# Routing weights of a mixture of experts spread to the partitions by DMA, from 16 copies in DRAM, instead of by matmul

### Which function is being tuned?

```python
def _L1_ffn_ref(hidden_states, gate_w, gate_bias, We_gate, We_up, We_down, Ws_gate, Ws_up, Ws_down):
    ...
    tidx, tw = _gate(x, gate_w, gate_bias)
    T = x.shape[0]
    w_dense = jnp.zeros((T, E), tw.dtype).at[jnp.arange(T)[:, None], tidx].add(tw)

    def body(acc, ws):
        wg, wu, wdn, cw = ws
        hmid = jax.nn.silu(x @ wg) * (x @ wu)
        return (acc + cw[:, None] * (hmid @ wdn), None)
    y, _ = jax.lax.scan(body, jnp.zeros_like(x), (We_gate, We_up, We_down, w_dense.T))
    y = y.reshape(b, s, h)
    shared = jax.nn.silu(hidden_states @ Ws_gate) * (hidden_states @ Ws_up) @ Ws_down
    return y + shared
```

### What does the change do?

The spreading matmul and its matrix are taken out. The turned weights (fp32, 64 experts x 512 tokens) are written by four DMAs to a DRAM buffer `CWD` that holds each row 16 times; when all have landed, two DMAs per pair of experts read their rows back into 64 partitions each of one of four slots `CW`, partition p from copy p mod 16. All of these are issued by the sync engine's queue, which now also stores the finished chunk between them. The silu is written in place in PSUM; VectorE multiplies first by the weight, then by up. Gate and up have three PSUM banks each, where they had two, and gate of a unit waits for the product three units before it. The step that split the weights in two fp16 parts is gone, and the weights are turned after unit 30 instead of 32. The logits and their exp move from unit 13 to 14.

```diff
--- before.py
+++ after.py
@@ -47,10 +47,12 @@
-PREP = {"stats": 4, "variance": 5, "rstd": 6, "normalise": 8, "turn": 11, "low": 12, "logits": 13,
-        "exp": 13, "turn_exp": 16, "sigmoid": 17, "pairs": 18, "fours": 19, "groups": 20, "compare": 21, "rank": 22,
-        "reach": 23, "best": 24, "replace": 25, "chosen": 26, "sum": 27, "weights": 28, "parts": 29,
-        "turn_weights": UNITS - 1}
+PREP = {"stats": 4, "variance": 5, "rstd": 6, "normalise": 8, "turn": 11, "low": 12, "logits": 14,
+        "exp": 14, "turn_exp": 16, "sigmoid": 17, "pairs": 18, "fours": 19, "groups": 20, "compare": 21, "rank": 22,
+        "reach": 23, "best": 24, "replace": 25, "chosen": 26, "sum": 27, "weights": 28,
+        "turn_weights": 30}
+SLOTS = 4
+COPIES = 16
@@ -100,8 +102,8 @@
         CB = sb("CB", [P, 256], BF16)
-        SEL = sb("SEL", [P, PAIRS * 128 + 128], F16)
-        CWT = sb("CWT", [P, CHUNK], F16)
+        CWB = sb("CWB", [P, SLOTS * CHUNK])
+        CWD = nc.dram_tensor("CWD", (CHUNKS * NE, COPIES, CHUNK), F32).ap()
         IDR = sb("IDR", [P, P], F32R)
@@ -140,7 +142,6 @@
         causal = CB[:, 128:256]
-        ident_h = SEL[:, PAIRS * 128:PAIRS * 128 + 128]
@@ -159,8 +160,8 @@
         ld_x = [sem(f"ld_x{q}") for q in range(4)]
-        ld_w, ld_vec, ld_bias, ld_cf, ld_cb, ld_sel, ld_wd = (
-            sem(n) for n in ("ld_w", "ld_vec", "ld_bias", "ld_cf", "ld_cb", "ld_sel", "ld_wd"))
+        ld_w, ld_vec, ld_bias, ld_cf, ld_cb, ld_wd = (
+            sem(n) for n in ("ld_w", "ld_vec", "ld_bias", "ld_cf", "ld_cb", "ld_wd"))
         ld_gu = sem("ld_gu")
@@ -195,8 +196,10 @@
         wd_hi, wd_lo = sem("wd_hi"), sem("wd_lo")
-        e_gate, e_up, e_cw, e_silu, e_act, e_prod, e_hi, e_lo, e_down = (
-            sem(n) for n in ("e_gate", "e_up", "e_cw", "e_silu", "e_act", "e_prod", "e_hi", "e_lo", "e_down"))
+        cw_out = sem("cw_out")
+        ld_cw = [sem(f"ld_cw{k}") for k in range(SLOTS)]
+        e_gate, e_up, e_silu, e_act, e_prod, e_hi, e_lo, e_down = (
+            sem(n) for n in ("e_gate", "e_up", "e_silu", "e_act", "e_prod", "e_hi", "e_lo", "e_down"))
         y_cp, y_tr, x4_done, stored = (sem(n) for n in ("y_cp", "y_tr", "x4_done", "stored"))
@@ -234,16 +237,16 @@
-        CWS = US[:, :].bitcast(F16)
-        PAH = PA[:, 0:256].bitcast(F16)
+        CWT = VP[:, 1024:1280]
+        CW = [CWB[:, k * CHUNK:(k + 1) * CHUNK] for k in range(SLOTS)]
         SIL = [BUF[:, p * 512:(p + 1) * 512] for p in range(2)]
+        SHARED = BUF[:, 2560:3072]
         PRF = [BUF[:, 1024 + p * 512:1536 + p * 512] for p in range(3)]
...
         YNC, TURN = ROT[:, 0:512], ROT[:, 512:1024]
-        EG = [PS[:, 0:512], PS[:, 512:1024]]
-        EU = [PS[:, 1024:1536], PT[:, 0:512]]
-        EC = [PT[:, 512:1024], PT[:, 1024:1536]]
+        EG = [PS[:, k * 512:(k + 1) * 512] for k in range(3)]
+        EU = [PT[:, k * 512:(k + 1) * 512] for k in range(3)]
         BNC, MEAN, VAR, SPREAD, RSC = (LN3[:, a:b] for a, b in ((0, 24), (24, 28), (28, 32), (32, 36), (36, 40)))
@@ -277,7 +280,6 @@
             sp.dma_start(GUW[:, :], gu.rearrange("p k m -> p (k m)")).then_inc(ld_gu, 16)
-            sp.dma_start(SEL[:, :], cf16).then_inc(ld_sel, 16)
             sp.dma_start(WD[:, :], wd.rearrange("p k m -> p (k m)")).then_inc(ld_wd, 16)
@@ -296,11 +298,35 @@
-            with sp.Fori(0, CHUNKS) as c:
+            def store(c):
                 sp.wait_ge(x4_done, c + 2)
...
                              ).then_inc(stored, 16)
+
+            def spread_weights(c, ahead):
+                sp.wait_ge(g_cwt, c + 1)
+                rows = CWD[bass.ds(c * NE, NE), :, :].rearrange("e n (r k t) -> k r e n t", k=2, t=P)
+                for k in range(2):
+                    for r in range(2):
+                        sp.dma_start(rows[k][r], CWT[k * NE:(k + 1) * NE, r * P:(r + 1) * P].unsqueeze(1)
+                                     .broadcast_to([NE, COPIES, P])).then_inc(cw_out, 16)
+                sp.wait_ge(cw_out, 64 * (c + 1))
+                for u in range(PAIRS):
+                    if not begins(c) or u >= SLOTS:
+                        sp.wait_ge(e_act, c * PAIRS + u - SLOTS + 1)
+                    for k in range(2):
+                        sp.dma_start(CW[u % SLOTS][k * FF:(k + 1) * FF, :],
+                                     CWD[bass.ds(c * NE + 2 * u + k, 1), :, :].rearrange("o n t -> (o n) t")
+                                     .unsqueeze(0).broadcast_to([FF // COPIES, COPIES, CHUNK])
+                                     ).then_inc(ld_cw[u % SLOTS], 16)
+                    if ahead and u == 9:
+                        store(c - 1)
+
+            spread_weights(0, False)
+            with sp.Fori(1, CHUNKS) as c:
+                spread_weights(c, True)
+            store(CHUNKS - 1)
             sp.wait_ge(stored, 16 * CHUNKS)
@@ -596,15 +622,13 @@
                 if not begins(c):
-                    act.wait_ge(e_cw, PAIRS * c)
-                s.activation(CWT[:, :], PAH[:, 0:CHUNK], ACT.Copy).then_inc(g_cwt, 1)
+                    act.wait_ge(cw_out, 64 * c)
+                s.activation(CWT, PA[:, 0:256], ACT.Copy).then_inc(g_cwt, 1)
...
                 act.wait_ge(e_gate, n + 1)
-                if not (begins(c) and u < 2):
-                    act.wait_ge(e_prod, n if u == 0 else n - 1)
-                s.activation(SIL[u % 2], EG[u % 2], ACT.Silu).then_inc(e_silu, 1)
+                s.activation(EG[u % 3] if u < PAIRS else SHARED, EG[u % 3], ACT.Silu).then_inc(e_silu, 1)
@@ -1003,9 +1027,9 @@
                 pe.wait_ge(g_cw, c + 1)
-                for t in range(4):
+                for t in range(2):
                     cols = slice(t * 128, (t + 1) * 128)
-                    ins = nc.tensor.transpose(PAH[:, cols], CWS[:, cols], ident_h)
+                    ins = nc.tensor.transpose(PA[:, cols], YNC[:, 256 + t * 128:256 + (t + 1) * 128], ident)
                 ins.then_inc(g_cwtr, 1)
@@ -1013,31 +1037,12 @@
                 cols = ncols(c, CHUNK)
-                if not (begins(c) and u < 2):
-                    pe.wait_ge(e_silu, n if u == 0 else n - 1)
-                three(EG[u % 2], GUH[:, at:at + 128], GUL[:, at:at + 128], YHI[:, cols], YLO[:, cols],
+                if not (begins(c) and u < 3):
+                    pe.wait_ge(e_prod, n - 2)
+                three(EG[u % 3], GUH[:, at:at + 128], GUL[:, at:at + 128], YHI[:, cols], YLO[:, cols],
                       start=True, stop=True).then_inc(e_gate, 1)
-                if u >= 2:
-                    pe.wait_ge(e_act, c * PAIRS + u - 1)
-                elif u == 0 and not begins(c):
-                    pe.wait_ge(e_prod, n)
-                three(EU[u % 2], GUH[:, at + 128:at + 256], GUL[:, at + 128:at + 256], YHI[:, cols], YLO[:, cols],
+                three(EU[u % 3], GUH[:, at + 128:at + 256], GUL[:, at + 128:at + 256], YHI[:, cols], YLO[:, cols],
                       start=True, stop=True).then_inc(e_up, 1)
-
-            def routed(c, u):
-                n = c * UNITS + u
-                if u < PAIRS:
-
-                    if u == 0:
-                        pe.wait_ge(g_cwt, c + 1)
-                    elif u >= 2:
-                        pe.wait_ge(e_prod, n - 1)
-                    mm(EC[u % 2], SEL[:, u * 128:(u + 1) * 128], CWT[:, :],
-                       start=True, stop=True).then_inc(e_cw, 1)
-
-            def hidden(c, u):
-                gate_up(c, u)
-                routed(c, u)
@@ -1061,7 +1066,7 @@
                 for u in range(4, UNITS):
-                    hidden(c, u)
+                    gate_up(c, u)
                     if not last:
@@ -1073,23 +1078,20 @@
-            pe.wait_ge(ld_sel, 16)
             pe.wait_ge(gu_split, 3 * B + 2)
...
             turn_weights(0)
-            routed(0, 0)
-            routed(0, 1)
-            hidden(0, 2)
-            hidden(0, 3)
+            gate_up(0, 2)
+            gate_up(0, 3)
             pe.wait_ge(wd_lo, UNITS // STAGE_UNITS)
...
                 for u in range(3):
-                    hidden(c + 1, u)
+                    gate_up(c + 1, u)
                     down(c, UNITS - 3 + u)
-                hidden(c + 1, 3)
+                gate_up(c + 1, 3)
                 turn_sum(c, False)
@@ -1295,7 +1297,7 @@
             ch = Chain(dve, g_chain)
-            PER = 47
+            PER = 44
@@ -1395,19 +1397,13 @@
                     ch.settle()
-                    ch.did(v.scalar_tensor_tensor(tiles4(cw), tiles4(t1), ROUTED_SCALE,
-                                                  rec.unsqueeze(2).broadcast_to([P, 4, NE]), ALU.mult, ALU.mult))
-                elif step == "parts":
-
-                    parts = CWS.rearrange("p (t k e) -> p t k e", t=4, k=2)
-                    ch.settle()
-                    op(v.tensor_copy(parts[:, :, 0, :], tiles4(cw)))
-                    op(v.tensor_tensor(tiles4(t2), tiles4(cw), parts[:, :, 0, :], ALU.subtract))
```

(17 more changed lines are left out.)

### What does the profiler show before the change?

How to read it: one execution, slowest core, us unless ns; L and a number is a source line. 1 busy time by engine, 2 the same in 40 slices (tenths; PEclk the granted TensorE clock), 3 DMA queues, 4 the chain that set the end, 5 groups by cost and what they waited for, 6 DMA issues and landing times.

```text
span 1080.2 us, 20899 instructions
## 1 busy us (share of the span) xinstructions
PE 1012.2 (94%) x5928; PEld 756.1 (70%) x5928; DVE 830.4 (77%) x1862; ACT 574.4 (53%) x967; POOL 615.8 (57%) x726
## 2 busy tenths in 40 slices
PE   4686699999999998699999999999999999999998
PEld 3564477777777776477777777777777777777775
DVE  5776588888888888768679679679679678778654
ACT  0553255666666565455565555555555565565543
POOL 7120576676767666655565565555555555555554
PEclk9999599999999999799999999999999999999999
DMA  9100011111111110000000000000000000000000
GB/s 360 53 0 1 18 27 31 27 27 29 28 27 28 29 27 18 1 1 1 12 0 0 11 0 0 11 0 0 11 0 0 11 0 0 11 0 0 11 1 10
DMA packets 21882, 22.21 MB, mean 21 GB/s; under 512 B 4672, under 2 KB 21184, under 8 KB 21440
## 3 DMA queue, kind: packets, MB, share of 16 engines
q1 hardware_dynamic: 21824, 21.62, 6.4%
HBM read 11.12 MB, written 2.10 MB: 12 GB/s over the span
## 4 chain that ended last, share of the span: by engine, by line
PE 86%; DVE 7%; issue 2%; POOL 2%; ACT 1%; DVEq 1%; DMA 1%; SPq 0%; POOLq 0%; ACTq 0%
PE PS L665 9%; PE PS L666 9%; PE PS L667 9%; PE PB L1048 6%; PE PB L1051 6%; PE PB L1049 6%; PE PT L1035 6%; PE PS L844 3%; PE PT L665 3%; PE PT L666 3%; PE PT L667 3%; PE PT L867 3%; PE PB L882 2%; PE PT L869 2%; PE PA L665 2%
## 5 line engine op out<-in xcount | busy, mean ns | idle before, releaser
L607 ACT ACTIVATE BUF<-PS 128x512 f32<-128x512 f32 x264 | 157.1, 595 | 201.7 <-PE PS L667 200.7
L1485 DVE TENSOR_TENSOR BUF<-BUF,PT 128x512 f32<-128x512 f32 x256 | 176.0, 687 | 15.9 <-DVE BUF L1479 3.4
L444 POOL TENSOR_TENSOR WL<-BUF,WH 128x512 fp32r<-128x512 f32 x88 | 115.4, 1311 | 106.8 <-ACT WH L614 106.8
L444 POOL TENSOR_TENSOR HID<-BUF,HID 128x512 fp32r<-128x512 f32 x88 | 113.9, 1294 | 92.5 <-ACT HID L614 92.2
L665 PE MATMUL PS<-YHI,GUH 128*128 (+1 forms) x400 | 159.5, 399 | 0.6 <-DVE X L1290 0.6
L666 PE MATMUL PS<-YLO,GUH 128*128 (+1 forms) x400 | 158.1, 395 | 0.0
L667 PE MATMUL PS<-YHI,GUL 128*128 (+1 forms) x400 | 157.0, 393 | 0.0
L444 POOL TENSOR_TENSOR PRX<-BUF,PRX 128x512 fp32r<-128x512 f32 x88 | 113.8, 1293 | 72.0 <-ACT PRX L614 71.9
L1479 DVE TENSOR_TENSOR BUF<-BUF,PS 128x512 f32<-128x512 f32 x128 | 87.8, 686 | 81.0 <-PE PS L667 46.9
L1265 DVE TENSOR_REDUCE MX<-PS 128x2 f32<-128x512 f32 (+1 forms) x192 | 128.3, 687 | 8.2 <-PE PS L833 5.9
L1479 DVE TENSOR_TENSOR BUF<-BUF,PT 128x512 f32<-128x512 f32 x128 | 87.2, 682 | 41.9 <-PE PT L667 41.8
(11 more groups left out here) (277 smaller groups left out, 2519.2 us busy)
## 6 DMA issues: line engine op xcount, KB each, us to landing
YLO<-YHI SPq DMA_DIRECT2D x256, 32.0 KB, 1.8
GUW<-gu SPq DMA_DIRECT2D x1, 4224.0 KB, 16.4
WD<-wd SPq DMA_DIRECT2D x1, 2112.0 KB, 23.3
X<-x SPq DMA_DIRECT2D x4, 512.0 KB, 5.7
out<-X SPq DMA_DIRECT2D x8, 256.0 KB, 2.3
SEL<-cf SPq DMA_DIRECT2D x1, 1056.0 KB, 18.9
W<-small SPq DMA_DIRECT2D x1, 960.0 KB, 7.9
CF<-cf SPq DMA_DIRECT2D x1, 361.0 KB, 7.0
```

The source lines that it names most:

```text
L444: g.tensor_tensor(PRL[u % 3], PRF[u % 3], PRH[u % 3], ALU.subtract).then_inc(e_lo, 1)
L607: s.activation(SIL[u % 2], EG[u % 2], ACT.Silu).then_inc(e_silu, 1)
L1485: v.tensor_tensor(PRF[u % 3], SIL[u % 2], EC[u % 2] if u < PAIRS else EU[u % 2], ALU.mult).then_inc(e_prod, 1)
```

### How fast was the old version?

| | |
|---|---|
| time, median of 3 runs (lowest to highest) | 1085.61 us (1084.43 to 1087.91) |
| the profiled execution: own time, span | 1081.9 us, 1080.2 us |
| mean granted TensorE clock | 0.98 |
| PE busy | 1012.2 us (94%) |
| DVE busy | 830.4 us (77%) |
| ACT busy | 574.4 us (53%) |
| POOL busy | 615.8 us (57%) |
| chain that ended last: PE, DVE | 86%, 7% |
| line 1035, the spreading matmul, in that chain | 6% |
| the eight copies of the turned weights (line 600) start | 450.1 to 995.0 us |

### What happened to the run time?

Slower: a run takes 16.6% more time than it did.

The kernel became slower: 1266.57 us (1264.37 to 1267.92, 4 runs) against 1086.01 us (1084.43 to 1087.91, 4 runs). The ratio is 1.166, with a 95% interval of 1.163 to 1.169. That is 181 us more, where 20 us less had been forecast. The profiled execution has a span of 1264.4 us and a mean granted clock of 0.92.

What follows compares the result with a forecast made beforehand. The prediction took TensorE to bound the experts' stage from about 450 us to the end. It summed 1085.6 - 59 (matmul) + 7 (VectorE lumps) + 22 (boundary stalls) + 9 (first chunk) = 1065 us, between 1040 and 1098.

Steps and rivals of the forecast that it cites:

- The loads themselves, 256 KB per 2.1 us, run four slots ahead and should keep up: Weight loads for each pair of experts in the experts' stage: expected to keep pace, with no time added to the sum.
- the latency at the boundary: Store 9 us, load 2.5, with the product 13 after the copy; TensorE stalls 3.2 us at each of seven boundaries, 22 us.
- the first chunk: At the first chunk nothing hides the weights' round trip and TensorE was half idle already: 9 us more.
- The slower case that the prediction named: Store or row reads 5 us longer in each of eight chunks, unhidden, or stalls lower the clock: 1105 us; slower had chance 0.25.
- The removed matmul: In the experts' stage, one of ten 0.232 us matmuls leaves each of 256 pairs: 59 us less if nothing else limits.
- VectorE's lumps: VectorE nearly full while preparing the next chunk's routing; lumps three PSUM banks don't hide cost 1 us per chunk, 7 us.
- The clock: Part of the way to slower: stalls might also lower TensorE's clock, 0.67 in the half-idle stretch; no separate size or chance.

### Why was the prediction wrong?

The change removes one matmul of ten for each pair of experts and brings the routing weights to the partitions through DRAM instead. 1065 us were forecast, between 1040 and 1098; 1266.57 us came.

**The step that failed: "The loads themselves, 256 KB per 2.1 us, run four slots ahead and should keep up".** They don't, and this is the main cause. A load's source was written with 4 as its outermost dimension, and the DMA ran at 102 GB/s with 0.26 of sixteen engines busy, that is on four of them. Exactly four packets were in flight for 80% of a stretch in the middle of a chunk, and never fewer. A unit's 256 KB then take 2.56 us, and units came every 2.6 us where TensorE needs 2.09 for its nine matmuls. Loads that run slots ahead hide a latency, but not a rate. With 16 outermost instead of 4, and nothing else changed, the kernel took 1124.7 us: 142 us less, and a chunk took 83.0 us instead of 100.6. With one stored copy the same step between 4 and 64 outermost was worth 125 us (1190.95 to 1065.53 us). The Trainium skill, in "DMA: Bandwidth & Descriptors", under "Rules for kernel authors", has the rule: "an outermost dim of size c < 16 — e.g. a leading zero-stride broadcast of c copies — confines the whole DMA to at most c engines". The trace agrees: a share of 0.26 of sixteen engines is 4.2, for c = 4.

**The term that was mis-sized: the latency at the boundary.** The weights go through a store to DRAM and a load back before the first product of a chunk. 9 us were put down for the store and 3.2 us for TensorE's stall. The store of 2 MB took 13.55 us until the first load was issued. The estimate went by loads of x in 512-byte pieces, at 5.7 us for 512 KB; the store's four took 8.1 us each in the median, and their issuing alone kept the queue for 6.25 us. The load was put at 2.5 us and took 5.4 until its product started, 3.4 with 16 outermost. TensorE stalled 12 us at a boundary, and 9.4 with 16 outermost. In the first chunk, for which 9 us were put down, it idled 20.2 us, and 17.8 with 16 outermost. The slower case that the prediction named, 5 us more in each chunk for the store or the reads, came true here and was too small: store and load took 18.9 us where 11.5 had been estimated. With one copy stored and read instead of sixteen, the kernel with loads on all engines went from 1124.7 to 1065.5 us. That is 59 us, and with all partitions on one row in both kernels, 70.

**The removed matmul: right, as far as the runs show it.** 59 us were expected. The best variant, with one stored copy and loads on all engines, has units every 2.08 us where nothing stops TensorE, and the kernel before had them every 2.32. It gained only 16.5 us in all (1082.0 to 1065.5 us), so 43 us stay behind. 39 of these lie in seven chunks that take 76.0 us instead of 70.4. In one of them TensorE idled 1.3 us at the boundary and 2.0 us where VectorE had come back to the top of its loop and sat 5.6 us; how the rest divides is open.

**VectorE's lumps: not where they were expected.** 1 us per chunk was given to VectorE's preparation of the next routing. With loads on all engines, and sixteen copies or one, TensorE was busy for 10 of 10 us in just this stretch, with VectorE at 9.3 to 9.7 of 10, so the lumps cost nothing there. The idle time seen in the faster of the two lay at the chunk's start.

**The clock** was named in the way to the slower side and is a small part. At the boundary the granted clock was 0.50, its lower level of 1.2 GHz, where TensorE had idled 12 us. Its matmuls then started 0.43 us apart instead of 0.23 for the first 2.6 us. After the 3.4 us of idle that followed VectorE's return to the top of its loop they did so for 5 us more. That is some 18 matmuls that lose 0.2 us each: an estimated 3.6 us of the 22.7 by which a chunk grew.

TensorE at these places in one chunk after the change, start and duration:

```profile
568.03 0.79 PE L689 MATMUL PS<-YHI,GUH 128*128 x1 [12.05 <-DVE BUF L1480]
...
569.48 0.63 PE L689 MATMUL PT<-YHI,GUH 128*128 x1
569.90 0.63 PE L690 MATMUL PT<-YLO,GUH 128*128 x1
...
573.27 0.39 PE L689 MATMUL PS<-YHI,GUH 128*128 x1
573.50 0.39 PE L690 MATMUL PS<-YLO,GUH 128*128 x1
...
583.07 0.79 PE L689 MATMUL PS<-YHI,GUH 128*128 x1 [3.39 <-DVE BUF L1480]
```

Laid end to end, the kernel before less the matmul is 1082.0 - 59 = 1023 us. To that come 43 us that the best variant doesn't gain, 59 for sixteen copies written and read, and 142 for loads on four engines. These are differences between successive kernels, so they make up the 1267 us by construction; they show the sizes and prove no cause.

### What carries over to other kernels?

Before a stream of DMAs is taken to keep up, hold its rate against the stage, and read the outermost dimension of its source. Here a DMA share that stayed at 4/16 while an engine waited for loads meant that they ran on four engines, and swapping two dimensions was worth 142 us.

Copies made to avoid a contention have to be written first, and where a round trip stands at the head of a chunk, that writing is latency. Here the copies cost 59 to 70 us, and reading one row with all partitions, which they were there to avoid, cost 10.

### What did the runs show of the hardware?

- Loads with 4 outermost ran at 102 GB/s with exactly four packets in flight for 80% of the time; with 16 outermost up to 19 were in flight, and a 2 KB packet took 84 ns in the median in both.
- Sixteen DMA engines that read one 2 KB row for 64 partitions gave 159 GB/s at a busy share of 0.97; with 16 copies of the row 157 GB/s took a share of 0.52. Over the whole kernel the single row cost 8% more engine time.
- Stores from SBUF to DRAM in 512-byte pieces went at 176 GB/s with the engines 0.80 busy; one 512 KB DMA of 1024 such pieces kept the sync queue for 1.6 us on average (6.25 / 4), between 0.58 and 2.64 us.
- VectorE's return to the top of its loop costs idle time that no semaphore explains, "issue" in the trace. It was 2.0 us a chunk before (12.1 us in 6) and 5.15 us after the change (30.9 in 6). It does not follow the amount that the DMA moves: with 16 copies and 16 outermost it was at most 2.3 us, beside 174 GB/s. It was 5.1 to 5.3 us in both kernels with loads on four engines, at some 100 GB/s, and 3.5 to 5.6 us in both kernels that read one row on all engines. What delays it was not tried and stays open.
